# Expert tiles: the old-row gather goes first, two result slots, and DVE copies the gather indices

**Trace summary.** How to read it: one execution, slowest core, us unless ns; L and a number is a source line. 1 busy time by engine, 2 the same in 40 slices (tenths; PEclk the granted TensorE clock), 3 DMA queues, 4 the chain that set the end, 5 groups by cost and what they waited for, 6 DMA issues and landing times. The chain is left out here.

```text
span 1862.5 us, 25330 instructions
## 1 busy us (share of the span) xinstructions
PE 1399.1 (75%) x7380; PEld 1220.6 (66%) x7381; DVE 1206.9 (65%) x2268; ACT 617.0 (33%) x962; POOL 308.6 (17%) x379
## 2 busy tenths in 40 slices
PE   2778886519695967999999995799986146887774
PEld 1235661409494966999999994699983035777764
DVE  7897878357999957788788783422323885443431
ACT  2011110312020125888788784422202100332320
POOL 2011111025444000000000001200000401344443
PEclk9967995659897988999999997899996555988997
DMA  5000000743231347642212214721104302344431
GB/s 140 10 17 21 25 24 28 188 133 115 80 111 53 104 114 170 171 113 75 65 51 59 67 38 119 219 76 50 51 10 126 102 25 83 117 143 138 150 124 54
DMA packets 79844, 165.78 MB, mean 89 GB/s; under 512 B 15936, under 2 KB 44860, under 8 KB 78268
## 3 DMA queue, kind: packets, MB, share of 16 engines
q1 hardware_dynamic: 55112, 109.19, 20.3%
q10 hardware_dynamic: 18656, 32.59, 6.3%
q0 software_dynamic: 6000, 23.05, 3.8%
HBM read 121.25 MB, written 49.99 MB: 92 GB/s over the span
## 5 line engine op out<-in xcount | busy, mean ns | idle before, releaser
L1083 PE MATMUL at_acc<-at_h,at_q 125*125 (+1 forms) x2400 | 401.3, 330 | 53.5 <-DVE at_q L1031 30.4
L1083 PEld LDWEIGHTS at_acc<-at_h,at_q 125*125 125x125 f32 x2400 | 394.3, 189 | 60.5 <-issue 44.2
L800 DVE CUSTOM_DVE_ANT_0 pj_junk<-pj_as_bc,far 125x1250 bf16<-125x1250 f32 x120 | 220.3, 1898 | 19.9 <-DMA pj_as_bc<-as_dram 19.9
L1027 DVE TENSOR_TENSOR at_e<-at_e 125x1250 f32<-125x1250 f32 x120 | 174.7, 1456 | 76.7 <-ACT at_e L972 70.3
L1031 DVE SCALAR_TENSOR_TENSOR at_q<-at_e,at_cntt 125x1250 f32<-125x1250 f32 x120 | 175.4, 1462 | 13.3 <-PE at_acc L1083 0.8
L971 ACT ACTIVATE at_e<-at_d_bc,src_score 125x1250 f32<-125x1250 f32 x120 | 162.1, 1351 | 54.1 <-DVE at_q L1031 45.4
L339 PE MATMUL ps_c<-b1h,a1h 125*128 x476 | 139.7, 374 | 37.0 <-DVE b1h L489 25.9
L972 ACT ACTIVATE at_e<-at_d_bc,src_score 125x1250 f32<-125x1250 f32 x120 | 160.2, 1335 | 0.0
L339 PEld LDWEIGHTS ps_c<-b1h,a1h 125*128 x476 | 47.3, 103 | 127.0 <-issue 118.5
L489 DVE TENSOR_SCALAR b1h<-cols,col_t 125x313 f16 x476 | 116.9, 308 | 0.0
L1135 POOL TENSOR_TENSOR mx_w_lo<-mx_w,mx_w_hi 128x768 fp32r<-128x768 f32 x9 | 17.9, 1993 | 588.6 <-ACT mx_w_hi L1184 588.6
(11 more groups left out here) (293 smaller groups left out, 2501.4 us busy)
## 6 DMA issues: line engine op xcount, KB each, us to landing
ex_w<-in_w_dram SPq DMA_DIRECT2D x16, 1152.0 KB, 6.7
at_d_bc<-dd_dram SPq DMA_DIRECT2D x12, 1093.8 KB
h_dram<-pj_ht ACTq DMA_DIRECT2D x30, 337.8 KB
agg_dram<-at_agg SPq DMA_DIRECT2D x12, 840.0 KB
mx_a_in<-agg_dram ACTq DMA_DIRECT2D x30, 336.0 KB
pj_w<-in_W_dram SPq DMA_DIRECT2D x18, 384.0 KB, 4.9
mx_w<-in_W_out_dram SPq DMA_DIRECT2D x18, 384.0 KB, 3.8
at_h<-h_dram ACTq DMA_DIRECT2D x2, 3377.5 KB
```

What stands on the lines that cost most here:

```text
L800: dve.tensor_tensor_reduce(out=junk[:, j % 2, :], in0=as_bc[:, h % 2, :], in1=far[:, j, :], scale=1.0, scalar=-3e38, op0=ALU.add, op1=ALU.max,
L1027: dve.tensor_tensor(e[:, i % EB, 0, :], e[:, i % EB, 0, :], e[:, i % EB, 1, :], ALU.max).then_inc(greater, 1)
L1083: last = pe.matmul(acc[:, b, o * CH:(o + 1) * CH], q[:, i % QB, j * P:(j + 1) * P], hs, start=(i == 0 and o == 0), stop=(i == NT - 1), ski ...
```

**Starting point.**

| what | value |
|---|---|
| median of 3 runs | 1865.01 us (1863.4 to 1866.82) |
| profiled execution | 1864.28 us |
| its span | 1862.5 us |
| TensorE matmul busy in the span | 1399.1 us (75%) |
| DVE busy in the span | 1206.9 us (65%) |
| from 1600 us to the end, 262.5 us: TensorE, DVE, Pool busy | 184.04, 96.51, 110.41 us |
| granted TensorE clock in that stretch | 0.87 |
| `yo` additions, whole run | 24, 1018 ns each, 88.6 us idle before them, for the `yg` gather |

**Reference program.**

```python
xf = layernorm(x)                                   # (1250, 768)
scores = softmax(xf @ gate_weight.T, axis=-1).T      # (8, 1250)
vals, idx = top_k(scores.reshape(-1), 2 * 1250)
gate = zeros(8 * 1250).at[idx].add(vals).reshape(8, 1250)
h = gelu(einsum('sd,edh->esh', xf, w1) + b1)         # 768 -> 384
out = einsum('esh,ehd->esd', h, w2) + b2             # 384 -> 768
y = einsum('es,esd->sd', gate, out)
return x + y
```

**Change tried.** Pool's order in a tile that is not an expert's first becomes: gather old rows, scatter the tile before, gather tokens three tiles ahead. A first tile keeps the old order. The second product alternates between two slots of `f2`, so its wait on `y_added` lets it run one tile further ahead. The indices of both gathers (`ix`, `iy`) are copied by DVE: `iy` right after the addition, `ix` right after the low half of the next tile's tokens.

```diff
@@ -1382,6 +1382,7 @@
         ln = layernorm_turned(nc, sem, "ln2", None, xt_hi, xt_lo, ctx, y, stats, xn_dram)
         f2 = ln["turn"]
 
+        seated = sem("ex_seated")
         w1_in = sem("ex_w1_in")
         w2_in = sem("ex_w2_in")
         gw_in = sem("ex_gw_in")
@@ -1505,9 +1506,6 @@
 
                 def gather_x(n, h):
 
-                    if not (isinstance(n, int) and n == 0):
-                        pool.wait_ge(xturned, n)
-                    pool.tensor_tensor(ix[:, :], idx[:, bass.ds(n, 1)], zero[:, :], ALU.add).then_inc(ix_made, 1)
                     pool.wait_ge(ix_made, n + 1)
                     hold(h)
                     pool.indirect_dma_start(xg[:, :], None, xn_dram[:, :], rows_at(ix), bounds_check=N - 1,
@@ -1515,11 +1513,8 @@
 
                 def gather_y(n, h, first):
 
-                    if not (isinstance(n, int) and n == 0):
-                        pool.wait_ge(y_added, n + 1)
                     if first:
                         pool.wait_ge(put, n * 16)
-                    pool.tensor_tensor(iy[:, :], idx[:, bass.ds(n, 1)], zero[:, :], ALU.add).then_inc(iy_made, 1)
                     pool.wait_ge(iy_made, n + 1)
                     hold(h)
                     pool.indirect_dma_start(yg[:, :], None, out_dram[:, :], rows_at(iy), bounds_check=N - 1,
@@ -1535,7 +1530,7 @@
                 def scatter_y(n, h):
 
                     pool.wait_ge(iz_made, n + 1)
-                    pool.wait_ge(y_added, n + 2)
+                    pool.wait_ge(y_added, n + 3)
                     hold(h)
                     pool.indirect_dma_start(out_dram[:, :], rows_at(iz), yo[:, :], None, bounds_check=N - 1,
                                             oob_is_err=False).then_inc(put, 16)
@@ -1543,7 +1538,7 @@
                 for e in range(2):
                     split_low(pool, e, e)
                 pool.sem_inc(held, 1)
-                pool.wait_ge(idx_made, 1)
+                pool.wait_ge(seated, 1)
                 pool.memset(xg[:, :], 0.0).then_inc(numbered, 1)
                 pool.memset(yg[:, :], 0.0).then_inc(numbered, 1)
                 pool.wait_ge(numbered, 15)
@@ -1557,9 +1552,14 @@
                 pool.reg_mov(done, 0)
 
                 def tile(n, first):
-                    scatter_y(n - 1, n * 4 + 1)
-                    gather_x(n + AHEAD, n * 4 + 2)
-                    gather_y(n, n * 4 + 3, first)
+                    if first:
+                        scatter_y(n - 1, n * 4 + 1)
+                        gather_x(n + AHEAD, n * 4 + 2)
+                        gather_y(n, n * 4 + 3, True)
+                    else:
+                        gather_y(n, n * 4 + 1, False)
+                        scatter_y(n - 1, n * 4 + 2)
+                        gather_x(n + AHEAD, n * 4 + 3)
                     aim(n, n * 4 + 4)
 
                 for e in range(EX):
@@ -1767,8 +1767,16 @@
                 step(dve.tensor_copy(listed[:, :, :], ps[:, 2, 0:5 * SL].rearrange("p (a s) -> p a s", a=5)))
                 dve.tensor_tensor(sum_i[:, :], listed[:, 0, :], listed[:, 1, :], ALU.add)
                 step(dve.tensor_tensor(sum_g[:, :], listed[:, 4, :], listed[:, 3, :], ALU.add))
-                dve.tensor_scalar(idx[:, :], sum_i[:, :], float(NOBODY), None, ALU.add)
                 dve.tensor_tensor(gates[:, :], sum_g[:, :], listed[:, 2, :], ALU.add).then_inc(idx_made, 1)
+                dve.tensor_scalar(idx[:, :], sum_i[:, :], float(NOBODY), None, ALU.add).then_inc(seated, 1)
+
+                def aim_x(n):
+
+                    dve.tensor_copy(ix[:, :], idx[:, bass.ds(n, 1)]).then_inc(ix_made, 1)
+
+                def aim_y(n):
+
+                    dve.tensor_copy(iy[:, :], idx[:, bass.ds(n, 1)]).then_inc(iy_made, 1)
 
                 def low(n):
 
@@ -1782,7 +1790,7 @@
                     dve.wait_ge(f2_full, n + 1)
                     dve.wait_ge(yg_in, n * 16 + 16)
                     dve.wait_ge(iz_made, n + 1)
-                    dve.scalar_tensor_tensor(out=yo.rearrange("p (a c) -> p a c", a=2), in0=f2[:, 0, :, 0:384],
+                    dve.scalar_tensor_tensor(out=yo.rearrange("p (a c) -> p a c", a=2), in0=f2[:, bass.ds(n % 2, 1), :, 0:384].rearrange("p o a n -> p (o a) n"),
                                              scalar=gates[:, bass.ds(n, 1)], in1=yg.rearrange("p (a c) -> p a c", a=2),
                                              op0=ALU.mult, op1=ALU.add).then_inc(y_added, 1)
 
@@ -1802,6 +1810,7 @@
 
                 def tile(n, e, first):
                     low(n + 1)
+                    aim_x(n + 2)
                     more = first and 0 < e < EX - 1
                     if more:
                         dve.wait_ge(w1_hi_made, e + 2)
@@ -1812,18 +1821,26 @@
                     dve.tensor_tensor(hid_lo[:, :, :], g[:, :, :], f32(hid_hi[:, :, :]), ALU.subtract).then_inc(hid_made, 1)
                     if not (first and e == 0):
                         add(n - 1)
+                        aim_y(n)
                     if more:
                         low_w1(e + 1, 3, KD).then_inc(w1_lo_made, 1)
                         dve.wait_ge(w2_hi_made, e + 2)
                         low_w2(e + 1).then_inc(w2_lo_made, 1)
 
-                dve.sem_inc(y_added, 1)
+                dve.sem_inc(y_added, 2)
+                dve.wait_ge(seated, 1)
+                aim_x(0)
+                aim_y(0)
                 low(0)
+                aim_x(1)
                 done = dve.alloc_register("tiles_added")
                 dve.reg_mov(done, 0)
                 for e in range(EX):
                     each_tile(dve, e, done, lambda n, first: tile(n, e, first))
-                add(dve.snap(done, min_val=EX * LEAST_TILES, max_val=MOST_TILES) - 1)
+                n = dve.snap(done, min_val=EX * LEAST_TILES, max_val=MOST_TILES)
+                dve.wait_ge(xturned, n + 2)
+                aim_x(n + 2)
+                add(n - 1)
 
             @block.tensor
             def _(pe):
@@ -1917,10 +1934,11 @@
                 def second_product(n, s):
                     pe.wait_ge(hid_made, n + 2)
                     pe.wait_ge(y_added, n + 1)
+                    slot = bass.ds(n % 2, 1)
                     for m in range(KH):
                         for h_part, w_part in ((hid_hi, w2_hi), (hid_hi, w2_lo), (hid_lo, w2_hi)):
                             for a in range(2):
-                                last = pe.matmul(f2[:, 0, a, 0:384], h_part[:, m, :], w_part[:, s, m, a * 384:(a + 1) * 384],
+                                last = pe.matmul(f2[:, slot, a, 0:384].rearrange("p o n -> p (o n)"), h_part[:, m, :], w_part[:, s, m, a * 384:(a + 1) * 384],
                                                  start=(m == 0 and h_part is hid_hi and w_part is w2_hi),
                                                  stop=(m == KH - 1 and h_part is hid_lo))
                     last.then_inc(f2_full, 1)
```

**Effect.** Faster: a run takes 1.8% less time than it did.

The changed kernel takes 1830.32 us (median of 4 runs, 1829.12 to 1833.7), against 1864.26 us for the kernel before in the same comparison: a ratio of 0.9819, with a 95% interval of 0.9802 to 0.9836, or 33.9 us less. The profiled execution took 1830.03 us.

A forecast was written before the change was run, and what follows sets the result against it. The chain through Pool between additions was taken to bound ordinary tiles, falling from 10.10 us to 8.5, 1.6 less. Sixteen such tiles give about 25 us, first tiles nothing: 1840 us, range 1828 to 1856.

The forecast's parts named there:

- the case for a slower kernel: Expert stage: DVE, in order, reaches the token index late and Pool stands at that gather; about 1878 us, chance of slower 0.05.
- the loop through the token gather and TensorE: Ordinary tile: the token gather (3.9 us landing) waits for DVE's low half, not only the transposes; estimated at 8 us around.

**Why the prediction was right, and what was mis-sized.**

**The main cause is the order of Pool's indirect DMAs.** The kernel was forecast to go from 1865 to 1840 us (1828 to 1856) and went to 1830.32. The reason given was that the scatter and the token gather would no longer stand between an addition and the next gather of old rows, in an ordinary tile (one that is not an expert's first). That holds: with the kernel before changed in that order alone the time was 1835.21 us against 1869.62 beside it, a ratio of 0.9822, and the full change has 0.9819. With the old order put back into the changed kernel the ratio was 0.9932, and 23 of the 24 additions waited for old rows again, 122.8 us in all. The slot and the copies together thus gave 12 us under the old order, while beside the new order the times show nothing of them: the parts do not add up. In the traces the order alone took 31.6 us from the loop of additions, the full change 36.9.

**The second result slot is not needed for the gain.** The prediction described TensorE's wait for the addition but priced only the order and the index copies. With one slot instead of two the ratio was 0.9825, inside the interval of the change (0.9802 to 0.9836). In the traces, one of each, the ordinary tile takes 8.15 us with one slot and 7.87 with two. The difference lies where TensorE ran below its full clock: tiles with a granted clock of 1.00 take 7.78 us on average in both (8 and 11 tiles), the others 8.5 us with one slot (8 tiles) and 8.1 with two (5). So the slot may hide a slow second product. TensorE's wait for the addition, 44.2 us before and 15.7 with the order alone, was mostly an effect of the late addition and not a cause.

**The index copies on DVE are worth little, and cost a little.** With them back on Pool the ratio was 0.9824. In the trace the ordinary tile is then 0.66 us longer (8.53 against 7.87), about half of it from three tiles of 9.3 to 10.4 us; the times do not resolve it. The copies on DVE cost in a first tile, as the case for a slower kernel in the prediction had it: DVE reaches the token index only behind its weight subtractions and low halves, and Pool stands meanwhile. For the seventh expert's first tile the kernel before shows, in Pool's timeline (start us, duration us, engine, line, operation, what, idle time ahead and what ended it):

```profile
1791.89 1.41 POOL L1513 DMA_INDIRECT ex_xg<-xn_dram,ex_ix  x1 [0.41 <-issue]
...
1794.52 1.03 POOL L1525 DMA_INDIRECT ex_yg<-out_dram,ex_iy  x1 [0.30 <-issue]
```

4.76 and 7.39 us after the addition's start at 1787.13 us. The changed kernel, whose addition starts at 1761.68 us:

```profile
1768.14 0.19 POOL L1502 TENSOR_TENSOR ex_junk<-ex_gates 128x1 f32<-128x1 f32 x1 [3.07 <-DVE ex_ix L1775]
1768.85 1.04 POOL L1511 DMA_INDIRECT ex_xg<-xn_dram,ex_ix  x1 [0.52 <-issue]
...
1770.28 1.04 POOL L1520 DMA_INDIRECT ex_yg<-out_dram,ex_iy  x1 [0.15 <-issue]
```

7.17 and 8.60 us after it, with 3.07 us of Pool waiting for DVE's index. That tile grew from 11.33 to 13.19 us. In all five traces with the copies on DVE it took 13.1 to 13.4 us, in the three with the copies on Pool 11.3 to 11.5. The mechanism was right, but it bites in one tile of seven: in the five longer ones (about 14 us) the gather of old rows waits for the scatter anyway, and the last expert has no next weights to subtract. The prediction counted nothing for first tiles; together they took 1.7 us more than before.

**The mis-sized term is the ordinary tile: 8.5 us forecast, 7.87 measured.** The prediction named the loop that ends it, from an addition through the next scatter's landing to the copy of the scatter indices on Pool, and put it at 8.1 us: the scatter issued at 4.0 us, 3.1 us to land, about 1 us to the next addition. In the trace of the changed kernel, in the tile from 1774.87 to 1782.71 us, the scatter issued at 3.41 us, because the second of two issues in a row came 1.42 us after the first and not the 1.8 assumed; 3.81 us passed until Pool went on; and 0.62 us more to the addition: 7.84 in all. So the sum of this loop was close in part by luck: the landing was put too short by 0.7 us, and the two other steps too long by 0.6 and 0.4 us. The other 0.4 us of the forecast were a margin for the loop through the token gather and TensorE. With the token gather alone delayed by 1.2 us, twelve of sixteen ordinary tiles still took 7.75 to 8.26 us, so that loop does not end a usual tile.

Sixteen ordinary tiles gave 38.6 us where 25.6 were counted. Of the 13 us between, 10 are the 0.63 us just told; the rest is that the tile of 10.10 us on which the prediction built was shorter than the mean of 10.28. The first tiles took 1.7 us of it back, and 2.6 us were lost ahead of the loop, before any edited instruction, so the span shrank by 34.2 us.

**What stays open.** With the scatter issued 1.3 us later (and the token gather behind it), the trace's ordinary tile grew by 0.97 us, and in 13 of 16 the wait for the scatter's indices still ended last. The runs' ratio (0.9861, against 0.9819) shows only about half of that growth. How sharply the scatter's loop outruns the token loop is therefore not settled; the main cause does not hang on it.

The Trainium skill (DMA: Bandwidth & Descriptors, "Anatomy of one DMA — SWDGE (gpsimd) path") gives about 2.0 us plus the bytes at 436 GB/s for a DMA issued by GpSimd. For a tile of 128 rows of 768 floats, 393,216 bytes, that makes an estimate of 2.9 us. The trace of the kernel before comes near it: its scatters, behind which the next issue follows only after 2.1 us, land in 3.1 us at the median. The changed kernel's median of 3.5 us, and its 6.6 to 7.2 us beside weight loads, lie above it. Its last scatter, with nothing beside it, lands in 2.9 us, but it moves only 0.26 MB, for which the same sum gives an estimate of 2.6 us.

**What to carry to other kernels.**

Where one engine issues several dependent DMAs per step, look in the chain for issues that stand between a result and the transfer which the next result needs: putting that one first gave here, by the times, all of the gain (a ratio of 0.9822 against 0.9819), and no buffer was needed for it. A wait that follows from the late step, as TensorE's for the addition, may vanish by itself, so try the order alone before a second buffer. Moving a tiny copy to another engine brings that engine's order along: the copy waits behind whatever stands ahead of it there. And ask what ends the step next. Here the scatter's landing does, because the one buffer for the scatter indices must be free first; but TensorE's matmuls fill 177.5 of the loop's 221.5 us, so not much idle time is left behind it.

**What the runs showed of the hardware that was not expected.**

Two indirect DMAs issued back to back on Pool, with one tiny operation between them, start 1.42 us apart (1776.86 and 1778.28 us), although each shows Pool busy for 1.03 us; with an index copy between them as well it was 2.1 to 2.2 us.

TensorE's clock did not fall at one fixed point of a wait. In the run with the token gather delayed, it was granted in full during 3.9 us of idling, stood at 0.95 over the next 1.5 us of work, and only then went to 0.50, the 1.2 GHz level, for 3.2 us. With the index copies back on Pool it fell in one tile while TensorE still stood idle, 2.97 us in all (us, busy us and count of PE, PEld, DVE, ACT, POOL, then granted TensorE clock, DMA share, GB/s):

```profile
1694.70:1696.20 1.50, 0.00 (x0) 0.00 (x0) 0.98 (x1) 0.00 (x0) 0.19 (x1) 0.70 0.52 209
1696.20:1698.20 2.00, 1.98 (x8) 1.98 (x9) 0.00 (x0) 0.40 (x2) 1.41 (x3) 0.50 0.00 0
```

And in the changed kernel it did not fall at all in the work behind 3.43 us of idling:

```profile
1783.70:1787.60 3.90, 3.84 (x25) 3.81 (x26) 1.17 (x5) 0.87 (x2) 2.71 (x6) 1.00 0.15 36
```

No run here shows what decides. In six ordinary tiles of the first two runs the wait cost twice, once as idle time and once in the second product behind it at half clock: they took 9.3 to 10.6 us, about 2 us more than most. But half clock alone does not make a tile long: in the changed kernel the tile from 1753.74 us on has a granted clock of 0.73 and takes 7.94 us, and its addition still waited last for the scatter's indices.
